# Cross-attention on one core: the rest columns turned by transposing DMAs, queries stacked in four pieces

### Which function is being tuned?

```python
q = heads(x @ W_q); k_t = heads(text @ W_k); v_t = heads(text @ W_v)
probs_t = softmax(einsum('bhsd,bhtd->bhst', q, k_t) * Dh ** -0.5)
text_out = einsum('bhst,bhtd->bhsd', probs_t, v_t)
k_ip = heads(ip @ W_k_ip); v_ip = heads(ip @ W_v_ip)
qsem = l2norm(einsum('bhst,bte->bhse', probs_t, text))
fused = einsum('bhsd,bhnd->bhsn', q, k_ip) * Dh ** -0.5 + 0.5 * einsum('bhse,bne->bhsn', qsem, l2norm(ip))
ip_out = einsum('bhsn,bhnd->bhsd', softmax(fused) * mask[:, None], v_ip)
out = (text_out + ip_out) @ W_out + b_out + x
```

### Which lines change?

The two rest transposes on TensorE and the copy by ScalarE go. In their place SyncE issues one transposing DMA per group, from the split rest in SBUF to the turned rest in SBUF; the split rest gets two buffers and another order of its columns. The product takes the rest parts after all the main parts. The main columns' transposes alternate between two PSUM banks. The 16 stacking copies of a tile are issued in four pieces of four, one behind the transposing DMA of each of the first four groups; the store of the finished tile stands in the fifth group. An fp16 identity on GpSimd is no longer made.

```diff
         assert cut[0] <= cut_inputs
         e = part(P, NG, HG, T)
-        e_rest = part(P, 2, 2, 2, 32, dt=F16)
+        e_rest = part(P, 2, 2, 2 * 2 * 32, dt=F16)
         rest_up = part(P, 2, 2, 32)
         eT = part(P, 2, 2, HG * P, dt=F16)
...
             sp.wait_ge(part_max, 3)
             sp.dma_start(w_stage[:, 1], w_v_ip.rearrange("(c p) n -> p c n", p=P)).then_inc(ld_vip, 16)
-            def stack_queries(n, u):
-
-                if not before(n, 2):
+            QUARTERS = [(hl, j) for hl in range(2) for j in range(0, HG, 2)]
+
+            def stack_queries(n, u, quarter):
+
+                hl, first = QUARTERS[quarter]
+                if quarter == 0 and not before(n, 2):
                     sp.wait_ge(scores, (n - 1) * NG)
-                for bank in range(2):
-                    sp.wait_ge(q_hi[bank], n + 1)
-                    sp.wait_ge(q_lo[bank], n + 1)
-                for hl in range(2):
-                    for j in range(HG):
-                        for k in (2 * hl, 2 * hl + 1):
-                            sp.dma_start(q_stack[32 * k:32 * k + 32, u, j, :],
-                                         q_hl[32 * j:32 * j + 32, hl, :]).then_inc(ld_qs[u], 16)
+                if first == 0:
+                    for bank in range(2):
+                        sp.wait_ge((q_hi, q_lo)[hl][bank], n + 1)
+                for j in (first, first + 1):
+                    for k in (2 * hl, 2 * hl + 1):
+                        sp.dma_start(q_stack[32 * k:32 * k + 32, u, j, :],
+                                     q_hl[32 * j:32 * j + 32, hl, :]).then_inc(ld_qs[u], 16)
+
+            def transpose_rest(i, par):
+
+                sp.wait_ge(rest_lo, i + 1)
+                sp.sem_inc(rT_go, 1)
+                if not (known(i) and i < 2):
+                    sp.wait_ge(prod, i - 1)
+                    sp.sem_inc(rT_go, 1)
+                sp.dma_start_transpose(rT[:, par], e_rest[:, par].rearrange("p a n -> p (a n)")
+                                       ).then_inc(ld_rT[par], 16)
             inputs_read(sp)
-            stack_queries(0, 0)
-            stack_queries(1, 1)
+            for n in range(2):
+                for quarter in range(4):
+                    stack_queries(n, n, quarter)
             prepared(sp)
             for n, u, _b, _f in tiles(sp):
-                if loads_ahead(n):
-                    sp.wait_ge(xhat_ready, n + 1)
-                    load_x(n + 2, u)
-                if not before(n, 1):
-                    if not before(n, 3):
-                        residual_added(sp, n - 2)
-                    sp.dma_start(x_res[:, 1 - u, :], x_t[n - 1]).then_inc(ld_res[1 - u], 16)
-                    if not (known(n) and n + 1 >= NT):
-                        stack_queries(n + 1, 1 - u)
-                if not before(n, 2):
-                    residual_added(sp, n - 1)
-                    sp.dma_start(out_t[n - 2], y[:, u, :]).then_inc(st_y[u], 16)
+                for g in range(NG):
+                    transpose_rest(n * NG + g, (u * NG + g) % 2)
+                    if g == 0 and loads_ahead(n):
+                        sp.wait_ge(xhat_ready, n + 1)
+                        load_x(n + 2, u)
+                    if g == 0 and not before(n, 1):
+                        if not before(n, 3):
+                            residual_added(sp, n - 2)
+                        sp.dma_start(x_res[:, 1 - u, :], x_t[n - 1]).then_inc(ld_res[1 - u], 16)
+                    if g < 4 and not before(n, 1) and not (known(n) and n + 1 >= NT):
+                        stack_queries(n + 1, 1 - u, g)
+                    if g == 4 and not before(n, 2):
+                        residual_added(sp, n - 1)
+                        sp.dma_start(out_t[n - 2], y[:, u, :]).then_inc(st_y[u], 16)
             residual_added(sp, NT - 2)
             sp.dma_start(x_res[:, 1, :], x_t[NT - 1]).then_inc(ld_res[1], 16)
...
                                         ).then_inc(res_ready, 1)
-            def split_rest(i, g):
-
+            def split_rest(i, par, g):
+
+                parts = e_rest[:, par].rearrange("p a (l h t) -> p a l h t", l=2, h=2)
                 src = e[:, g, :, 0:32].rearrange("p (a h) t -> p a h t", a=2)
                 up = repeated(repeated(repeated(p_up[:].rearrange("p (a h t) -> p a h t", a=1, h=1), 3, 32), 2, 2),
                               1, 2)
                 pool.wait_ge(e_ready, i + 1)
+                if not (known(i) and i < 2):
+                    pool.wait_ge(ld_rT[par], (i - par) * 8)
                 if not (known(i) and i < 1):
-                    pool.wait_ge(rT_psum, i)
+                    pool.wait_ge(rest_lo, i)
                 nc.gpsimd.tensor_tensor(rest_up, src, up, ALU.mult).then_inc(rest_scaled, 1)
-                nc.gpsimd.tensor_tensor(e_rest[:, :, HI], src, up, ALU.mult).then_inc(rest_hi, 1)
+                nc.gpsimd.tensor_tensor(parts[:, :, HI], src, up, ALU.mult).then_inc(rest_hi, 1)
                 pool.wait_ge(rest_scaled, i + 1)
                 pool.wait_ge(rest_hi, i + 1)
-                nc.gpsimd.tensor_tensor(e_rest[:, :, LO], rest_up, e_rest[:, :, HI], ALU.subtract
+                nc.gpsimd.tensor_tensor(parts[:, :, LO], rest_up, parts[:, :, HI], ALU.subtract
                                         ).then_inc(rest_lo, 1)
             for n, u, _b, _f in tiles(pool):
                 for g in range(NG):
-                    split_rest(n * NG + g, g)
+                    split_rest(n * NG + g, (u * NG + g) % 2, g)
                     if g == 1 and not before(n, 2):
                         residual(n - 2, u)
...
                 if not (known(i) and i < 2):
                     act.wait_ge(prod, i - 1)
-                copy(eT[:, par, HI, :], ps[:, BANK_T, :], P_UP).then_inc(eT_hi, 1)
-
-            def copy_rest(i, par):
-
-                act.wait_ge(rT_psum, i + 1)
-                copy(rT[:, par].rearrange("p a s -> p (a s)"),
-                     ps[:, BANK_T + 1, 0:P].bitcast(F16)).then_inc(rT_ready, 1)
+                copy(eT[:, par, HI, :], ps[:, BANK_T + par, :], P_UP).then_inc(eT_hi, 1)
             def copy_stats(i, g, u):
...
                         exps(i + 1, 1 - par, (g + 1) % NG, u if g < NG - 1 else 1 - u,
                              (n + 1, 1 - u) if beside else None)
-                    copy_rest(i, par)
                     if not (known(i) and i < 1):
                         copy_stats(i - 1, (g - 1) % NG, u if g >= 1 else 1 - u)
...
                 pe.wait_ge(eT_hi, i + 1)
-                pe.wait_ge(rT_ready, i + 1)
...
                                              start=(hh == 0 and (e_part, t_part) == PASSES[0]), stop=False,
                                              skip_group_check=True)
+                pe.wait_ge(ld_rT[par], (i - par + 2) * 8)
+                for pr in range(2):
                     dst = ps[:, BANK_N + pr, 0:2 * W].rearrange("p (h w) -> p h w", h=2)[:, :, 0:WR]
                     for t_part in range(2):
                         last = nc.tensor.matmul(dst, rT[:, par, pr, :], t_rest[:, t_part, b, 2 * g + pr],
                                                 start=False, stop=(t_part == 1), skip_group_check=True)
                 last.then_inc(prod, 1)
-            def transpose_main(i, g):
-
-                if not (known(i) and i < 1):
-                    pe.wait_ge(eT_lo, i)
+            def transpose_main(i, par, g):
+
+                if not (known(i) and i < 2):
+                    pe.wait_ge(eT_lo, i - 1)
                 for j in range(HG):
-                    last = nc.tensor.transpose(ps[:, BANK_T, j * P:(j + 1) * P], e[:, g, j, TR:T], ident[:])
+                    last = nc.tensor.transpose(ps[:, BANK_T + par, j * P:(j + 1) * P], e[:, g, j, TR:T], ident[:])
                 last.then_inc(eT_psum, 1)
-
-            def transpose_rest(i):
-
-                pe.wait_ge(rest_lo, i + 1)
-                for pr in range(2):
-                    last = nc.tensor.transpose(
-                        ps[:, BANK_T + 1, pr * P // 2:(pr + 1) * P // 2].bitcast(F16),
-                        e_rest[:, pr].rearrange("p a h t -> p (a h t)"), ident16[:])
-                last.then_inc(rT_psum, 1)
             for k in range(len(jobs)):
...
                                 nb = (n + 1) // TPB
                         group_scores(i + 1, (g + 1) % NG, u if g < NG - 1 else 1 - u, nb)
-                    transpose_main(i, g)
+                    transpose_main(i, par, g)
                     if g == 0 and not before(n, 1) and not (known(n) and n + 1 >= NT):
                         queries(n + 1, (4,))
...
                         main_product(i - 1, 1 - par, (g - 1) % NG, pb)
-                    transpose_rest(i)
-
```

More of the change, by code:

```diff
@@ L95, in xattn_program @@
         ident = sb("ident", [P, P])
-        ident16 = sb("ident16", [P, P], F16)
         minus_half = sb("minus_half", [P, HEADS])
@@ L233, in xattn_program @@
                              "rest_lo"))
```

(11 more changed lines are left out.)

### Where does the old version spend its time?

One profiled execution on the slowest core, in us unless ns is written; L12 is line 12 of the kernel. 1 busy time (PEld: TensorE's weight loads), 2 busy tenths in 40 slices (PEclk: granted clock), 3 DMA queues, 4 the chain that ended last, 5 costly groups with the idle time before them and its releaser, 6 DMA issues.

```text
span 838.1 us, 25668 instructions
## 1 busy us (share of the span) xinstructions
PE 767.4 (92%) x8509; PEld 657.9 (78%) x8509; DVE 695.8 (83%) x2584; ACT 579.7 (69%) x1593; POOL 475.1 (57%) x734
## 2 busy tenths in 40 slices
PE   5995928899999999999999999999999999999884
PEld 3663727788888888888888888888888888888772
DVE  5538757898898889988889998989899989899863
ACT  1123658777777777788777777777777777787730
POOL 1211013666666666666666666666666666666652
PEclk9997969999999999999999999999999999999997
DMA  9583120222222222222222222222222222222110
GB/s 327 192 199 126 33 62 27 64 78 77 77 78 78 78 78 78 78 78 78 78 77 75 73 71 75 73 69 78 77 77 75 76 76 77 74 77 60 54 32 32
DMA packets 49892, 70.10 MB, mean 84 GB/s; under 512 B 15320, under 2 KB 31720, under 8 KB 49840
## 3 DMA queue, kind: packets, MB, share of 16 engines
q1 hardware_dynamic: 49840, 69.45, 28.0%
HBM read 36.41 MB, written 10.49 MB: 56 GB/s over the span
## 4 chain that ended last, share of the span: by engine, by line
PE 69%; DVE 9%; issue 3%; SPq 2%; ACT 2%; POOL 1%; DMA 0%; POOLq 0%; DVEq 0%; ACTq 0%
PE ps L1224 15%; PE ps L1188 15%; PE ps L1243 14%; PE ps L1259 6%; PE ps L1200 6%; DVE area L925 3%; DVE area L1004 3%; PE ps L1250 3%; PE ps L1226 3%; PE ps L1212 3%; SPq L378 2%; PE ps L1176 2%; PE ps L1266 2%; ACT area L709 1%; DVE area L760 1%
## 5 line engine op out<-in xcount | busy, mean ns | idle before, releaser
L603 ACT ACTIVATE area<-ps 128x512 f16<-128x512 f32 (+7 forms) x624 | 275.7, 465 | 151.8 <-PE ps L1259 53.6
L709 ACT ACTIVATE area<-ps,area,row_c 128x150 f32<-128x150 f32 x640 | 257.6, 495 | 1.5
L1243 PE MATMUL ps<-t_main,area 128*128 128x187 f16 x1920 | 203.0, 246 | 2.5 <-ACT area L603 1.5
L501 POOL TENSOR_TENSOR area<-area,p_up 128x128 f32<-128x128 f32 x160 | 64.2, 401 | 206.9 <-ACT area L709 203.3
L925 DVE TENSOR_REDUCE area<-ps 128x4 f32<-128x600 f32 x160 | 125.1, 782 | 54.9 <-PE ps L1200 48.1
L1243 PEld LDWEIGHTS ps<-t_main,area 128*128 128x128 f16 x1920 | 157.1, 98 | 16.6 <-issue 10.5
L943 DVE CUSTOM_DVE_ANT_0 area<-ps,area 128x150 f32<-128x150 f32 x640 | 161.0, 307 | 9.1 <-PE ps L1250 9.1
L1224 PE MATMUL ps<-wo_hl,area 128*128 128x320 f16 x960 | 162.1, 303 | 6.5 <-DVE area L1004 5.9
L764 DVE SCALAR_TENSOR_TENSOR area<-ps,area 128x512 f16<-128x512 f32 (+2 forms) x256 | 158.7, 650 | 3.3 <-ACT area L603 1.5
L1188 PE MATMUL ps<-area,wq_hl 128*128 128x128 f16 x2400 | 145.8, 220 | 3.2 <-DVE area L764 3.2
L1188 PEld LDWEIGHTS ps<-area,wq_hl 128*128 128x128 f16 x2400 | 138.1, 98 | 7.8 <-issue 3.9
(11 more groups left out here) (111 smaller groups left out, 940.9 us busy)
## 6 DMA issues: line engine op xcount, KB each, us to landing
area<-area SPq DMA_DIRECT2D x512, 40.0 KB, 1.9
x_in<-in_x SPq DMA_DIRECT2D x32, 320.0 KB, 3.0
area<-in_x SPq DMA_DIRECT2D x32, 320.0 KB, 3.3
out<-area SPq DMA_DIRECT2D x32, 320.0 KB, 2.3
area<-in_L_xattn_W_k SPq DMA_DIRECT2D x2, 1280.0 KB, 10.2
area<-in_L_xattn_W_v SPq DMA_DIRECT2D x1, 2560.0 KB, 17.7
area<-in_L_xattn_W_k_ip SPq DMA_DIRECT2D x1, 2560.0 KB, 10.1
area<-in_L_xattn_W_v_ip SPq DMA_DIRECT2D x1, 2560.0 KB, 10.4
```

The costliest lines, as they stand in the source:

```text
L603: return nc.scalar.activation(o, i, ACT.Copy, scale=scale)
L709: last = nc.scalar.activation(e[:, g, j, :], src, ACT.Exp, bias=s_bias[:, par, j // 2, j % 2:j % 2 + 1], scale=row_c[:, u:u + 1])
L1243: nc.tensor.matmul(ps[:, BANK_N + pr, hh * W:(hh + 1) * W], eT[:, par, e_part, j * P:(j + 1) * P], t_main[:, t_part, b, g * HG + j, :], st ...
```

### How long did it take before?

| | |
|---|---|
| time, median of 3 runs | 839.17 us (838.71 to 839.88) |
| the profiled execution: its time, its span | 839.9 us, 838.1 us |
| granted TensorE clock, mean share of full speed | 0.974 |

### Faster or slower?

Slower: a run takes 14.7% more time than it did.

The changed kernel takes 963.57 us (median of four runs, 960.48 to 964.15) against 839.52 us before in the same comparison: a ratio of 1.1471, 95% interval 1.1455 to 1.1488. That is slower by 124 us, just outside the range of the prediction.

What follows compares the result with a forecast made beforehand. TensorE was taken to bound the main loop. Idle time of 69 to 87 us waiting for the last stacking piece, against 18 us saved, summed to 890 to 908 us; forecast 898 us, range 845 to 960 us.

Steps and rivals of the forecast that it cites:

- the last piece behind the fourth group's split: SyncE's DMA queue: last stacking piece lands near 417.5 to 418.1 us, idling TensorE 2.3 to 2.9 us in 30 tiles.
- TensorE's work behind the wait: Fifth group's step: only TensorE's idle time was charged, 69 to 87 us over 30 tiles; nothing for slower matmuls afterwards.
- the saving: Rest transposes taken off TensorE: 0.11 us on the chain for each of 160 groups, about 18 us.
- a slow transposing DMA: SyncE's queue, five transposing DMAs beside sixteen stackings: issue estimated at 0.6 to 1.2 us; slower would push past the range.
- The other side: Stacking pieces issue much quicker than the full block, landing before the fifth group: about 821 us; chance of faster 0.12.

### Why the prediction had the direction and the mechanism, but not the size

**The main cause.** The queries of the next tile were stacked too late. A tile has five steps, one for each group of heads. After the change the scores at the start of a tile's fifth step stood waiting for the last of the 16 stacking copies, 96.2 us in 30 tiles, and behind that wait TensorE's granted clock was lower, which cost another 32 us. Less the 7.8 us that the change saves, this is nearly the whole loss of 124 us. With the stacking copies of tiles 2 to 31 left out, and all else of the change kept, the kernel took 831.25 us against 839.03 us before, so no other part of the change showed a cost of its own (the queue was then free for the transposing DMAs, too).

**Why the stack is late.** The queue had little to spare. Before, the last copy's issue ended near 412.9 us in the tile looked at; with the 1.3 to 1.4 us that passed after the changed tiles' last issue it landed near 414.3 us, 1.2 us ahead of the scores at 415.45 us (an estimate from these rows). In other tiles its 16 copies took up to 11.18 us instead of 10.05 us, so the margin there was smaller still. The change puts two things into this queue. One is the waits until GpSimd has split a group's rest columns into high and low parts: with the four pieces behind these waits alone, and no transposing DMA, the 16 copies took 13.35 us in a tile, and the kernel before became 45.5 us slower. The other is the issue of the transposing DMAs, 1.18 us each, of which three stand between the first copy and the last: with the pieces moved ahead, so that two transposing DMAs and no wait for the fourth split stood before the last copy, the kernel still took 882.41 us, 43.5 us more than before. Together, in the change, they exceed the margin by 3.2 us a tile on average.

**The step that held: the last piece behind the fourth group's split.** The prediction added the split's end, a transposing DMA's issue, four stacking issues and a landing, and came to a wait of 2.3 to 2.9 us. In the tile looked at after the change it was 2.81 us, by those four terms: 1.18 us for the transposing DMA, at the top of the 0.6 to 1.2 us estimated; 2.48 us for four copies; 1.9 us from the last issue to landing. Over 30 tiles the mean was 3.2 us, with single waits up to 5.4 us: 96 us instead of 69 to 87 us. What made the other waits longer stays open.

**The step that failed: TensorE's work behind the wait was taken to cost what it cost before.** The prediction's sum held the waits and the saving only, so a lower clock stood in it at nothing. But behind the first 29 of the 30 waits, 22 of the fifth steps took 6.51 to 8.08 us, and only seven the 5.66 or 5.67 us that most steps took before, since the granted clock was down: 0.75 on average in one such step, against 1.00 before. Over 29 tiles that is 196.0 against 164.3 us, 31.7 us. It is shown by the run in which TensorE turned an identity 24 times during the wait: the wait remained, the step fell back to 164.6 us, and the kernel took 930.17 us, 33.4 us less. Without this term the time would have been about 932 us (963.6 - 31.7), inside the range of 845 to 960 us, though above the 898 us forecast; with it the time left the range. The prediction had named a slow transposing DMA as what could push the time past its range; at 1.18 us this DMA was within the estimate.

**A term that was mis-sized: the saving.** The prediction took 0.11 us for each of 160 groups from the chain of waits, 18 us. With the wait for the stack removed the change was worth 7.8 us. A row of the chain says what ended last, not what would end next: VectorE, busy 83% of the span, stood close behind. In two of five steps TensorE came earlier only to wait for VectorE: for the low part of the outputs (9.9 us in total instead of 5.9 us) and for the low part of the inputs, as weights (6.7 us instead of 0.7 us).

**The other side did not come about.** The prediction's strongest rival was that stacking copies would be issued much quicker in pieces than in the full block. They were not: four took 2.42 to 2.48 us, against 2.49 us for the last four of the block.

With the measured terms the sum is 839.5 + 96.2 + 31.7 - 7.8 = 959.6 us, 4 us below the measured median of 963.57 us and 1 us below the 960.48 us of the execution from whose profile the wait and the step were read.

### What carries over to other kernels?

The queue that issues DMAs is an engine with its own order: before a DMA is put into it, or a wait ahead of what already stands in it, sum the issues between an input's first copy and its last, and compare with the margin at the consumer, here about 1.2 us in the tile looked at. A DMA that takes work off the busiest engine is not free if its issues, here three of 1.18 us ahead of the last copy, exceed such a margin. A new wait of some microseconds on TensorE can cost more than its length, here 31.7 us beside 96.2 us of waiting: price the step behind it at the lower clock too, and price a saving by the engine that ends next.

### What did the runs show of the hardware?

A transposing DMA of 128 x 256 fp16 from SBUF to SBUF held SyncE's queue for 1.18 us and landed 2.3 us after its issue, beside 0.59 us and 1.9 us for a plain copy of 32 rows (40 KB). The Trainium skill, "DMA: Bandwidth & Descriptors" (section "Issuing engines are not separate DMA queues"), calls the time that a sequencer takes to initiate a DMA usually small relative to the DMA. The measurement differs here, and it decides: the issue was about a third of the time to landing for the copy and half of it for the transposing DMA. Sixteen copies and five transposing DMAs took some 15.7 us of the queue in a tile of about 25 us.

The granted clock did not fall after every wait, and the length of the wait alone did not decide: in the changed kernel waits of 2.81 us were followed by a step of 5.67 us at one tile and of 6.89 us at another. With the pieces moved ahead, a wait of 1.92 us was followed by a step of 6.89 us and one of 2.88 us by a step of 5.66 us. In the two kernels whose waits were 1.25 us (pieces ahead) and 1.5 us (pieces behind the splits, no transposing DMA) on average, the fifth steps stayed near the 164.3 us of before, at 166.8 and 165.9 us over 29 tiles. Twenty-four transposes on TensorE during the wait, which compute nothing that is used, made the kernel 33.4 us faster than standing still.
